# Eight message tables in place of four in a two-layer graph network, and gathers of 128 indices

## The edit

`MTAB` goes from 4 to 8: in the loop each tile of a half has a table of its own, and each table one scatter a half. Four more tables are filled with zeros and loaded. Two tables share a semaphore at the load, and VectorE adds them when both have landed. The 50 gathers of the setup take all 128 indices of `ntype` (the last three are zero) into an `image` of 128 partitions, in place of 125; what is stored of it stays at 125. The semaphores `added` of the two forms of the loop are shared.

```diff
--- before.py
+++ after.py
@@ -30,7 +30,7 @@
 GW = H + 1 + NEL
 ACC_ROWS = 6400
 NTAB = HT
-MTAB = 4
+MTAB = 8
 K = 5
 GN = 8
 GT = 3
@@ -151,7 +151,7 @@
             sq = ssb("sq", [TE, LO, H + 1])
             rest, logit_parts = ssb("rest", [NEL, 3, NEL]), ssb("logit_parts", [NEL, 3, GW], BF16)
             rows = ssb("rows", [TE, LO, H + 1])
-            image = ssb("image", [TE, LO, 3, GW], BF16)
+            image = ssb("image", [P, LO, 3, GW], BF16)
             window_end_i = ssb("window_end_i", [1, NB], I32)
             window_f = ssb("window_f", [1, 2, NB])
             hi_c = ssb("hi_c", [TE, T])
@@ -236,7 +236,7 @@
                     for n, j in enumerate((0, LO // 2)):
                         sp.wait_ge(rows_ready, n + 1)
                         sp.dma_start(node_parts[TE * j:TE * (j + LO // 2), :].rearrange("(j p) f -> p j f", p=TE),
-                                     image[:, j:j + LO // 2, :, :].rearrange("p j k f -> p j (k f)")
+                                     image[0:TE, j:j + LO // 2, :, :].rearrange("p j k f -> p j (k f)")
                                      ).then_inc(tables, 16)
                     sp.dma_start(node_parts[N:N + P, :], zeros[:, 0:3 * GW // 2].bitcast(BF16)).then_inc(tables, 16)
                     sp.wait_ge(tables, 16 * 54)
@@ -256,7 +256,7 @@
 
                         for j in range(a, b):
                             p.indirect_dma_start(image[:, j, :, :].rearrange("p k f -> p (k f)"), None, logit_tab,
-                                                 bass.IndirectOffsetOnAxis(ap=ntype[0:TE, j:j + 1], axis=0)
+                                                 bass.IndirectOffsetOnAxis(ap=ntype[:, j:j + 1], axis=0)
                                                  ).then_inc(logit_rows, 16)
                     p.wait_ge(logit_out, 16)
                     p.wait_ge(loaded_nodes, 16 * 3)
@@ -423,7 +423,7 @@
                     v.wait_ge(logit_rows, 16 * LO)
                     for j in (0, LO // 2):
                         some = slice(j, j + LO // 2)
-                        split(rows[:, some, :], sq[:, some, :], [image[:, some, k, 0:H + 1] for k in range(3)])
+                        split(rows[:, some, :], sq[:, some, :], [image[0:TE, some, k, 0:H + 1] for k in range(3)])
                         v.sem_inc(rows_ready, 1)
 
         def cols(a, h, parts=TE):
@@ -450,12 +450,13 @@
 
 
         sp_passed, pe_passed = sem("sp_passed"), sem("pe_passed")
+        added = [sem(f"added{k}") for k in range(MTAB)]
         env = locals()
         branches(flag_i[0:1, 0:1], layer1_windows(nc, env), layer1_edges(nc, env))
 
 
         with ExitStack() as nodes:
-            tabs = nodes.enter_context(nc.sbuf_tensor("tabs", [TE, 4, LO * (H + 1)], F32))
+            tabs = nodes.enter_context(nc.sbuf_tensor("tabs", [TE, MTAB, LO * (H + 1)], F32))
             agg = nodes.enter_context(nc.sbuf_tensor("agg", [TE, LO, H + 1], F32))
             agg_flat = agg[:, :, :].rearrange("p j f -> p (j f)")
             work = nodes.enter_context(nc.sbuf_tensor("work", [TE, LO, H], F32))
@@ -478,9 +479,10 @@
                 def _(sp):
                     sp.dma_start(last_row[:, :, :, :].rearrange("p g j d -> p (g j d)").bitcast(I16),
                                  counts[TE, :].rearrange("(p c) -> p c", p=DP)).then_inc(row_in, 16)
-                    for i in range(MTAB):
-                        sp.dma_start(tabs[:, i, :], msg_acc[i][0:N, :].rearrange("(p j) f -> p (j f)", j=LO)
-                                     ).then_inc(tabs_in[i], 16)
+                    for i in range(MTAB // 2):
+                        for k in (i, i + MTAB // 2):
+                            sp.dma_start(tabs[:, k, :], msg_acc[k][0:N, :].rearrange("(p j) f -> p (j f)", j=LO)
+                                         ).then_inc(tabs_in[i], 16)
                     sp.wait_ge(degree_ready, 1)
                     sp.dma_start(degree_tab.rearrange("(p c) -> p c", p=DP), degree[:, :, :].rearrange("p g d -> p (g d)")
                                  ).then_inc(degree_out, 16)
@@ -515,14 +517,15 @@
                     v.wait_ge(flag_mm, 1)
                     link(v.tensor_reduce(flag_f[:, 1:2], ps_flag[0:1, 0:4], AX.X, ALU.add))
                     link(v.tensor_copy(flag_i[:, 1:2], flag_f[:, 1:2]))
-                    for i in range(1, MTAB):
-                        v.wait_ge(tabs_in[i], 16)
-                        if i >= 2:
-                            v.wait_ge(tab_read, i - 1)
-                        else:
-                            v.wait_ge(tabs_in[0], 16)
-                        v.tensor_tensor(agg_flat, tabs[:, 0, :] if i == 1 else agg_flat, tabs[:, i, :], ALU.add
-                                        ).then_inc(tab_read, 1)
+                    for i in range(MTAB // 2):
+                        v.wait_ge(tabs_in[i], 32)
+                        for k in (i, i + MTAB // 2):
+                            if k:
+                                n = 2 * i + (k != i) - 1
+                                if n:
+                                    v.wait_ge(tab_read, n)
+                                v.tensor_tensor(agg_flat, agg_flat if n else tabs[:, 0, :], tabs[:, k, :], ALU.add
+                                                ).then_inc(tab_read, 1)
 
                     v.wait_ge(degree_mm, 1)
                     link(v.tensor_scalar(stat[:, 0, :], ps_degree[0:TE, 0:LO], 1.0, None, ALU.add))
@@ -616,7 +619,7 @@
          "attr_read", "attr_sb", "hid_mm", "hid_sb", "hi_ready", "dst_ready", "z_mm", "z_read", "rows_mm", "adapt_ready",
          "gate_mm", "gate_sb", "same_ready", "msg_ready", "sum_mm", "sum_sb", "target_ready", "code_ready", "hot_ready",
          "count_mm", "slab_sb", "iotas", "passed", "dve_half", "first_ready", "off_ready", "last_hot"))
-    added = [sem(f"w_added{k}") for k in range(MTAB)]
+    added = env["added"]
     slab_out = [sem("w_slab_out_even"), sem("w_slab_out_odd")]
     NH = 2 * NB
     ADDS = 16 * HT // MTAB
@@ -1037,7 +1040,7 @@
     same_ready, msg_ready, sum_mm, sum_sb = sem("g_same_ready"), sem("g_msg_ready"), sem("g_sum_mm"), sem("g_sum_sb")
     gathered = [sem("g_gathered_even"), sem("g_gathered_odd")]
     idx_copied, target_ready = sem("g_idx_copied"), sem("g_target_ready")
-    added = [sem(f"g_added{k}") for k in range(MTAB)]
+    added = env["added"]
     pool_passed, cleared = sem("g_pool_passed"), sem("g_cleared")
     dve_half = sem("g_dve_half")
     NH = 2 * NB
```

## The program it belongs to

```python
h = jnp.maximum(_layernorm(x, axis=-1), 0.0)
# layer 0, with (src, dst) the edges
gate = jax.nn.silu(edge_attr @ W1.T + b1) @ W2.T + b2
gate = gate + adapt_logit          # emb[atom_z[src]] . (adaptW emb[atom_z[dst]])
mj = node_mult[dst]
msg = gate * h[dst] * (cw * mj)[:, None]
agg = jax.ops.segment_sum(msg, src, num_segments=N)
tot = jax.ops.segment_sum(mj, src, num_segments=N)
agg = agg / jnp.clip(tot, 1e-08, None)[:, None]
x = h + agg                        # then layer norm, gamma, beta, added to the input
# layer 1: five steps over the same edges
m = jax.ops.segment_sum(w[:, None] * h[row], col, num_segments=n)
h = (1.0 - ALPHA) * m + ALPHA * x
```

## Where the time went without the edit

| | |
|---|---|
| median of 3 runs | 4236.68 us (4230.67 to 4237.1) |
| the profiled execution, its span | 4240.32 us, 4238.4 us |
| GpSimd busy | 2607.4 us, 62% of the span |
| TensorE matmuls busy | 3030.2 us, 71% |
| scatters L665: count, busy, mean, idle before them | 1600, 2520.9 us, 1576 ns, 598.7 us |
| first and last scatter start | 318.8 us, 3407.1 us |
| gathers L258: count, median, first and last start | 50, 1211 ns, 116.6 and 210.7 us |
| VectorE waits for the scatters at L967 | 841.9 us |

### One profiled run, no edit

The page is one execution under the profiler, slowest core; times in us unless marked ns, Lnnn a source line. Parts: engine busy times, 40 slices in busy tenths (PEclk is TensorE's granted clock), DMA queues, the critical chain, the costliest instruction groups (busy, mean ns, idle before and its releaser), DMA issues. The chain is left out here.

```text
span 4238.4 us, 85839 instructions
## 1 busy us (share of the span) xinstructions
PE 3030.2 (71%) x18617; PEld 2264.5 (53%) x18617; DVE 2497.0 (59%) x14193; ACT 1872.7 (44%) x4874; POOL 2607.4 (62%) x1673
## 2 busy tenths in 40 slices
PE   0117777777777777777777777776777708999999
PEld 0015555556555555565555565555555505666666
DVE  1537777777777677777777777677777653111110
ACT  0006555565655655556566656565655500000000
POOL 0708888888888888888888888888878810000000
PEclk9757777777777777867777777777777658999999
DMA  4536666665666666666666666666666517676665
GB/s 43 146 93 102 94 93 94 96 96 95 96 91 94 95 94 97 96 93 95 94 97 95 96 95 96 89 95 97 96 94 94 69 54 293 247 284 250 254 260 210
DMA packets 628355, 515.46 MB, mean 122 GB/s; under 512 B 459450, under 2 KB 617747, under 8 KB 619476
## 3 DMA queue, kind: packets, MB, share of 16 engines
q1 hardware_dynamic: 330915, 420.22, 32.1%
q0 software_dynamic: 235456, 47.11, 24.7%
q10 hardware_dynamic: 61925, 47.34, 3.5%
HBM read 417.71 MB, written 96.70 MB: 121 GB/s over the span
## 5 line engine op out<-in xcount | busy, mean ns | idle before, releaser
L665 POOL DMA_INDIRECT msg_acc<-sums,target x1600 | 2520.9, 1576 | 598.7 <-issue 437.3
L728 PE MATMUL ps_rows<-window,dst_t 128*128 128x168 bf16 x4800 | 573.8, 300 | 478.2 <-DVE msg L973 477.3
L728 PEld LDWEIGHTS ps_rows<-window,dst_t 128*128 128x128 bf16 x4800 | 522.6, 127 | 560.7 <-issue 301.0
L1595 PE MATMUL ps_prop<-chunk,y_parts 125*96 125x504 fp8e4 (+1 forms) x3000 | 622.5, 367 | 0.0
L750 PE MATMUL ps_count<-code_hot,hi_hot 128*128 128x400 bf16 x1800 | 496.1, 392 | 172.6 <-ACT slab L831 172.6
L967 DVE TENSOR_SCALAR target<-firsts,trash 125x8 int32<-125x8 f32 x200 | 51.9, 260 | 841.9 <-DMA msg_acc<-sums,target 841.9
L738 PE MATMUL ps_sum<-msg,same 125*125 125x49 f32 x3200 | 518.7, 330 | 4.8 <-issue 4.8
L738 PEld LDWEIGHTS ps_sum<-msg,same 125*125 125x125 f32 x3200 | 511.6, 252 | 5.2 <-issue 5.2
L939 DVE TENSOR_SCALAR code_hot<-code_iota,code_in 128x400 bf16<-128x400 f16 x1800 | 502.5, 333 | 0.0
L814 ACT ACTIVATE gate<-ps_gate,adapt_cw,edge_cols 125x48 f32<-125x48 f32 x1600 | 496.8, 408 | 0.0
L1595 PEld LDWEIGHTS ps_prop<-chunk,y_parts 125*96 125x96 f16 x3000 | 361.4, 123 | 237.1
(11 more groups left out here) (186 smaller groups left out, 3352.2 us busy)
## 6 DMA issues: line engine op xcount, KB each, us to landing
chunk<-counts SPq DMA_DIRECT2D x55, 3150.0 KB, 10.0
dst_keys<-dst_rows SPq DMA_DIRECT2D x200, 250.0 KB
src_keys<-src_rows SPq DMA_DIRECT2D x200, 244.1 KB
hi_keys<-hi_rows SPq DMA_DIRECT2D x200, 244.1 KB
counts<-slab ACTq DMA_DIRECT2D x200, 200.0 KB
attr<-in_edge_attr_dram SPq DMA_DIRECT2D x200, 156.2 KB
msg_acc<-sums,target POOLq DMA_INDIRECT x1600
window<-node_parts SPq DMA_DIRECT2D x200, 126.0 KB
```

What stands on the lines that cost most here:

```text
L665: p.indirect_dma_start(msg_acc[k], bass.IndirectOffsetOnAxis(ap=target[:, par, i:i + 1], axis=0), sums[:, par, i, :], None, compute_op=ALU ...
L728: m = t.matmul(ps_row[:, i // RB, GW * (i % RB):GW * (i % RB + 1)], dst_t[:, par, TE * i:TE * i + P], window[:, par, k, :], start=(k == 0) ...
L1595: m = t.matmul(ps[0:2 * H, n % BANKS, 0:w], y_parts[:, s % 2, j, :], source[:, :, j, :], start=(j == 0), stop=(j == LO - 1))
```

## Expected

GpSimd's scatter issue and its waits for earlier scatters were taken to pace the message loop. Forecast: 4236.7 - 70 (loop) + 39 (tail) - 8 (setup) = 4198 us, range 4165 to 4238.

## On the chip

New time over old: 0.9889, so faster.

The changed kernel takes 4190.84 us (median of 4 runs, 4183.24 to 4194.65) and the kernel before 4236.89 us (4 runs): a ratio of 0.9889, with a 95% interval of 0.9869 to 0.9910.

The account below looks back on a forecast made before the run.

Parts of the forecast that it names:

- the time of a landing: Message loop: a scatter lands about 7.7 us after its issue, read from issue at 1503.77 and vector released at 1511.43.
- 70 us off the loop: Message loop: eight tables remove GpSimd's waits for earlier scatters, 59 us with up to 30 more; 70 us taken.
- The next limit: Message loop: chain of a half, last scatter two back to sums copied out, 15.1 us against 16.7, slack 1.5 us.
- The tail: After the loop: four more table loads cost 36.5 us and the last pair's second add 2.7, together +39 us.
- The setup: Before the loop: 50 gathers at 128 indices might save 13 us; with row length and zero fills unseparated, -8 us taken.

## Afterwards

### Why the prediction was right

The forecast was 4198 us with a range of 4165 to 4238 and a chance of 0.80 for faster; the kernel took 4190.8 against 4236.9. The direction, the place of the gain and the size held. One reading inside the argument, the time of a landing, did not.

**The main cause: GpSimd no longer waits for its earlier scatters.** GpSimd paces the message loop, with 1600 scatters of 1.58 us and 0.30 us between them. With four tables each scatter had to wait until the one four before it had landed, and GpSimd's idle time came to 598.7 us; with eight it is 518.7. The loop from first to last scatter fell from 3088.3 to 3010.3 us. That it is this wait and nothing else of the eight tables was shown by keeping all eight and making each scatter wait for the one four back: the loop took 3089.7 us again, and the kernel 4268.9. I forecast 70 us off the loop and 78.0 came. The loop is now at its issue rate: 15.05 us a half against 8 x (1.578 + 0.30) = 15.02.

**The reading that was wrong is the landing time.** I took 7.7 us from the start of an issue to the landing, for every scatter, from an issue at 1503.77 us and VectorE's release at 1511.43. These two don't belong together. VectorE waits for the last scatter of the half two back, and that one was issued at 1508.20 and landed at 1511.30, after 3.1 us; the issue at 1503.77 was the sixth of its half and landed at 1509.32. In the kernel before:

```profile
1508.20 1.55 POOL L665 DMA_INDIRECT msg_acc<-sums,target  x1 [0.30 <-issue]
...
1525.71 1.55 POOL L665 DMA_INDIRECT msg_acc<-sums,target  x1 [1.02 <-DMA msg_acc<-sums,target]
```

With eight tables and each scatter held until the one three before it had landed, a common 7.7 us would have made the loop about 4160 us; it took 3413, in one run. By the trace's semaphore signals the first three scatters of a half land 3.1 us after the start of their issue in the median (kernel before), the fourth to sixth 6.6, 6.9 and 6.4 us after, the longest 9.0. That 7.7 lies near the late ones is luck. The conclusion held all the same, since it needed only that some landings outlast four issues (7.4 us) and none outlasts eight (14.8 us), and since its price came from the waits that the trace showed and not from the 7.7.

**The next limit did not bind.** From the same pairing I counted a slack of 1.5 us in the chain over two halves (landing of the last scatter two halves back, target, messages, sums) and held back part of the gain for it: the waits offered 59 us and up to 30 more, and I took 70. Read rightly, the sums of the half that follows on that release were ready at 1518.90 and its first scatter started at 1525.71, a slack of 6.8 us. In the changed kernel the sums were ready 1.8 us or more ahead of the first scatter of every half after the second, 4.6 in the median, and GpSimd's idle time before the scatters fell by 80.0 us. So what the forecast missed in the loop, 8 us, it had held back for a limit that is further off.

**Why some land late.** In the kernel before, the late ones are those that are issued from 2 us before to some 5 us after the loads of a half: in one half the loads were issued from 1498.95 us on, and the scatters issued at 1498.18, 1500.07, 1501.92 and 1503.77 landed after 7.4, 7.0, 6.6 and 5.6 us, those before and after in 3.1 to 3.5. The DMA engines were 84% busy from 1499 to 1509 us, and 36% and 35% in the 6 and 7 us around it. Widening two of those loads, 244 KB each, from 125 to 128 partitions, with four tables kept, took the loop from 3088.3 to 3039.3 us and the kernel to 4191.3 us, as much as the whole change brought; the landings of the fourth to sixth scatter fell to 5.7, 5.7 and 4.4 us. So the late landings come in good part from the narrow width of these loads. That the loads crowd a few of the DMA engines fits this, but how busy each single engine was is not shown, and the part that stays was not traced further.

**The tail gave back what was forecast.** Four more tables at 9.1 us each and a second add after the last landing were priced at 39 us; the stretch from the last scatter to the first product grew from 107.8 to 146.0, by 38.2. What the forecast took as given is the 9.1 us: a table of 125 partitions loads at 128 to 137 GB/s with the DMA engines a third busy. Loaded as 128 partitions it comes at 412 to 436 GB/s, the stretch falls to 98.7 us with all eight tables, and the kernel takes 4142.9 us. The Trainium skill, page "DMA: Bandwidth & Descriptors", section "Why a DMA increments its semaphore by 16 and not by 1", states that a DMA runs on the largest number of engines up to 16 that divides the slowest dimension of both its sides. For 125 that is 5, and the trace agrees: 5 of 16 is 0.31, and a busy share of 0.32 was seen.

**The setup gave a little more than forecast.** I took 8 us for the 50 gathers, since the rows could not tell whether the count of indices or the length of a row made 1.21 us against 0.94. It was the count. With 125 indices put back alone the kernel took 4202.9 us, 12.0 more. The first scatter starts 11.4 us earlier in all. Whether the four more zero fills cost anything is not settled: with 125 indices put back it started at 321.6 us against 318.8 before the change, 2.8 later, and the traces of one and the same setup differ by 2.5.

### What to carry to other kernels

- Where one engine issues DMAs that wait for one another, compare the distance of the wait with the late landings, not with the median of all. Here four tables (7.4 us) were enough for most scatters (3.1 to 6.4 us and 0.77 us to start again), and still cost 78 us, for the two places in a half whose landings take 6.6 and 6.9 us in the median and up to 9.0.
- Ask which instructions a median covers. The 3.2 us that the profile gives for the scatters is that of the first three of each half, and the late ones are not among them.
- To read a landing off a timeline, make sure that the issue and the release belong to the same DMA: the wait names a half and a table, and the order of the issues gives the rest.
- Before adding buffers to cover a late DMA, see what crowds its engines. Two loads of 125 partitions made 128 brought as much (4191.3 us) as four more tables did with their load of 38 us; count the tail that each more buffer brings.
- Give a DMA a leading dimension that divides by 16 where padding allows it: 128 rows in place of 125 was worth 12 us in the gathers and 48 us in the loads of the tables.

### What was not expected of the hardware

- GpSimd's own time for a gather depends on the divisors of its count more than on the count: 0.85 us for 16 indices, 0.95 for 128, 1.20 for 125, 1.29 for 124 and 2.57 for 127. It follows the largest divisor up to 16. That is the number of engines by the rule of the Trainium skill's page "DMA: Bandwidth & Descriptors" (section "Why a DMA increments its semaphore by 16 and not by 1"), with which the order of these ten durations agrees; the engines of each gather were not counted.
- Eight tables of 1.2 MB in place of four, for scatters that add to random rows, changed nothing in the scatters that shows: 3089.7 us for the loop with eight and 3088.3 with four, at the same wait.
- Scatters on GpSimd's queue are held up by loads issued on another engine's queue: they land in 3.1 us away from the loads of a half and in 6.4 to 6.9 us beside them, and widening two of these loads from 125 to 128 partitions brought that to 4.4 to 5.7.
